# Both halves of a query unit next to each other in TensorE's order

**Profile.** One profiled execution on the slowest core, in us unless ns is written; L12 is line 12 of the kernel. 1 busy time (PEld: TensorE's weight loads), 2 busy tenths in 40 slices (PEclk: granted clock), 3 DMA queues, 4 the chain that ended last, 5 costly groups with the idle time before them and its releaser, 6 DMA issues. The chain is left out here.

```text
span 2307.3 us, 30885 instructions
## 1 busy us (share of the span) xinstructions
PE 2109.2 (91%) x10478; PEld 1448.5 (63%) x10479; DVE 1350.7 (59%) x2685; ACT 903.0 (39%) x1478; POOL 173.5 (8%) x205
## 2 busy tenths in 40 slices
PE   3457999999999999999999999966999999999998
PEld 1246666687666687666687666655875444444786
DVE  4735677776778776778776776665332222222466
ACT  2214555544655534565534555421112222222211
POOL 0300000000000000000000000014430000000354
PEclk9758999999999999999999999988999999999999
DMA  5124110125111025111024101035862222222576
GB/s 132 49 80 155 56 55 19 55 74 158 53 56 48 27 83 164 38 55 55 25 86 156 56 19 37 26 139 188 288 222 85 91 91 91 91 91 91 178 228 196
DMA packets 139071, 224.14 MB, mean 97 GB/s; under 512 B 19136, under 2 KB 68928, under 8 KB 136912
## 3 DMA queue, kind: packets, MB, share of 16 engines
q1 hardware_dynamic: 122256, 185.65, 24.8%
q0 software_dynamic: 10240, 33.56, 4.5%
q10 hardware_dynamic: 6464, 3.46, 0.6%
HBM read 142.87 MB, written 79.77 MB: 96 GB/s over the span
## 5 line engine op out<-in xcount | busy, mean ns | idle before, releaser
L876 PE MATMUL psV<-E,V 128*128 128x512 f32 (+3 forms) x1536 | 554.3, 494 | 0.0
L1094 DVE TENSOR_TENSOR E<-E,EB 128x1024 f32<-128x1024 f32 (+3 forms) x384 | 355.1, 955 | 113.0 <-ACT E L660 110.7
L660 ACT ACTIVATE E<-psS,negc 128x1024 f32<-128x1024 f32 (+1 forms) x320 | 323.5, 1022 | 196.9 <-PE psS L853 195.2
L876 PEld LDWEIGHTS psV<-E,V 128*128 128x128 f32 x1536 | 264.7, 190 | 181.3 <-issue 133.1
L1864 DVE TENSOR_TENSOR m_lh<-m_G,m_lh 128x256 f32<-128x256 f32 (+1 forms) x104 | 52.7, 507 | 357.8 <-ACT m_lh L1659 357.8
L1740 PE MATMUL m_G<-m_wgu,m_late 128*128 x576 | 259.1, 592 | 0.0
L853 PE MATMUL psS<-QT,KT 64*128 64x512 f32 (+3 forms) x2304 | 254.9, 358 | 0.9 <-ACT E L660 0.9
L853 PEld LDWEIGHTS psS<-QT,KT 64*128 64x128 f32 x2304 | 185.2, 186 | 63.6 <-issue 30.8
L1659 ACT ACTIVATE m_lh<-m_G 128x256 f32<-128x256 f32 (+1 forms) x104 | 46.7, 449 | 392.7 <-PE m_G L1740 216.5
L899 PE MATMUL psQ<-Wst,xnTh 128*128 128x256 f32 x896 | 186.9, 307 | 6.0 <-issue 5.2
L1740 PEld LDWEIGHTS m_G<-m_wgu,m_late 128*128 128x128 f32 x576 | 103.9, 190 | 103.3 <-issue 103.3
(11 more groups left out here) (310 smaller groups left out, 3457.8 us busy)
## 6 DMA issues: line engine op xcount, KB each, us to landing
EB<-bias_rows SPq DMA_DIRECT2D x32, 1024.0 KB, 5.6
sorted_rows<-zero SPq DMA_DIRECT2D x4, 4608.0 KB, 22.6
m_xq<-sorted_rows SPq DMA_DIRECT2D x72, 256.0 KB, 2.7
expert_rows<-m_yo SPq DMA_DIRECT2D x72, 256.0 KB, 2.0
Wst<-wq_parts SPq DMA_DIRECT2D x16, 1024.0 KB, 7.7
xtok<-in_x SPq DMA_DIRECT2D x8, 1024.0 KB, 8.6
xt<-in_x SPq DMA_DIRECT2D x32, 256.0 KB, 2.8
x_rows<-y SPq DMA_DIRECT2D x32, 256.0 KB, 2.0
```

Source lines behind the costliest of these rows:

```text
L660: act.activation(E[:, F % 4, :, 0:w], psS[F % 2][:, :, 0:w], ACT.Exp, bias=sb["negc"][:]).then_inc(e["exp_made"], 1)
L876: ins = pe.matmul(psV[:, h, q - 512 * c:q - 512 * c + w], V3[:, j, DH * (1 - h):DH * (3 - h)], E[:, F % 4, h, at:at + w], start=False, sto ...
L1094: ins = dve.tensor_tensor(E[:, F % 4, :, at:at + w], E[:, F % 4, :, at:at + w], EB[n % 2][:, :, q - P * j:q - P * j + w], ALU.mult)
```

**Old kernel.**

- median of 3 runs: 2315.57 us
- profiled execution: 2309.07 us, span 2307.3 us
- TensorE (PE) busy: 2109.2 us (91%)
- VectorE (DVE) busy: 1350.7 us (59%)
- ScalarE (ACT) busy: 903.0 us (39%)
- granted TensorE clock, mean: 0.964
- query matmuls (L899), xnTh / xnTl operands: 186.9 / 126.8 us busy

**Computes.**

```python
# attention block (B, S, D = 4, 1024, 512; 16 heads of 64, one shared k/v head)
xn = ln(x, g_norm)
q = l2norm((xn @ Wq) per head) * q_scale;  k, v = split(xn @ Wkv);  k = l2norm(k) * k_scale
k, v = concat(null_k, k), concat(null_v, v)
attn = softmax(causal(q @ k.T * 8 + rel_pos_bias))
x = x + ln((attn @ v) @ Wout, g_out)
# then a block of 8 experts (top 2) with a shared expert
x = x + moe(x, cond_64)
```

**Patch.** The second half of units 0 to 3 (Qb) stands right behind the first half (Qa). Qb of unit 0 goes from "mid" of iteration 2 to "pre" of iteration 1, of unit 1 from "end" of 4 to "end" of 3, of unit 2 from "pre" of 6 to "end" of 5, of unit 3 from "end" of 8 to "mid" of 7. Nothing else moves; ScalarE's and VectorE's tables are the same.

```diff
-PE_Q = {(1, "pre"): (("Qa", 0),), (1, "mid"): (("TQo", 0),), (2, "mid"): (("TQo", 1), ("Qb", 0)), (3, "end"): (("Qa", 1),),
-        (4, "end"): (("Qb", 1),), (5, "end"): (("Qa", 2),), (6, "pre"): (("Qb", 2),), (7, "mid"): (("Qa", 3),),
-        (8, "end"): (("TQe", 0), ("Qb", 3)), (9, "end"): (("TQe", 1),)}
+PE_Q = {(1, "pre"): (("Qa", 0), ("Qb", 0)), (1, "mid"): (("TQo", 0),), (2, "mid"): (("TQo", 1),), (3, "end"): (("Qa", 1), ("Qb", 1)),
+        (5, "end"): (("Qa", 2), ("Qb", 2)), (7, "mid"): (("Qa", 3), ("Qb", 3)), (8, "end"): (("TQe", 0),), (9, "end"): (("TQe", 1),)}
```

**Effect.** New time over old: 1.0113, so slower.

The changed kernel takes 2340.77 us (median of 4 runs, 2337.6 to 2348.63); the kernel before took 2314.79 us beside it (median of 4). The ratio is 1.0113, with a 95% interval of 1.0079 to 1.0146: 18 to 34 us slower. The profiled execution of the changed kernel was its slowest, 2348.63 us, with a mean granted clock of 0.959 where before's had 0.964.

What follows compares the result with a forecast made beforehand. TensorE was taken to bound the attention, so the time moves by what its idle time does. Lost cover 13, window's end 8 and a gain of 3 sum to 18 us slower, so 2333 us, range 2320 to 2348.

Steps and rivals of the forecast that it cites:

- The price of that wait: Iteration 2, values waiting for the copy of psV: without Qb of unit 0 TensorE idles 1.09 us, 12 x 1.09 = 13 us.
- The end of the window: Iteration 8 without Qb of unit 3: TensorE's wait before the null column's transposes grows about 0.7 us, 12 x 0.7 = 8 us.
- The forecast's way to a faster kernel: Window's end: VectorE's backlog freed, waits vanish, iteration-2 wait absorbed; 18 us gained, 2298 us; faster by over 0.3%: chance 0.10.
- The small gain that was put against it: Moving Qb of units 1 and 2: possible qn wait in iteration 7 against saved matmul-kind switches, taken as -3 us.
- a forecast of 11 us: For unit 3's halves alone together: longer waits of TQe and the null column's transposes at window's end, 12 x 0.9 = 11 us.

**Why the forecast of a slower kernel was right, and where its sum was off.**

**The main cause.** The change took the query half Qb of unit 0 out of the place where TensorE had to wait anyway. In iteration 2 the values of a fill may start only when VectorE has copied psV out (1.39 us), and Qb ran on TensorE in that time. With the halves of unit 0 alone put together the kernel took 2326.11 us against 2307.08, and a window, from one head to the next, grew from 66.33 to 67.65 us, 1.32 us. All of it has arisen by the scores of iteration 3, 19.51 us after the window's head where they stood at 18.18. That is over half of the 2.30 us by which the same window of the full change grew, or 12 x 1.32 = 16 us of about 27 us (twelve windows of 2.2 to 2.3 us each); the measured median difference is 26 us (18 to 34). When eight transposes with no use were put into the gap, the window of the full change stayed at 68.63 us to the hundredth.

Nothing behind the blocked values used the gap either. In the changed kernel the values waited until 713.77 us; the first fill of the scores that come next in TensorE's order needed an exponential that had ended at 711.6 us, yet these scores began at 716.12. The Trainium skill ("TensorE: Matmul & The Clock Gate", "Step-by-step: what each phase is for") says that matmuls stay in program order and that only weight loads are pulled ahead; these rows agree with it. On such an engine the order of the program decides what covers a wait.

**The price of that wait was read too low.** The forecast took the 1.09 us of idle time that the same place shows in the windows without query work, 13 us in all; the twelve windows lost 16. A start-to-start distance prices it better: between the transpose and the values stood 1.87 us with the 1.5 us of Qb between them, and 1.69 us without, so taking the work out saved 0.18 us there. In its new place it cost nearly its full length, 1.44 us: the values of iteration 1 started 8.48 us after the window's head instead of 7.04. The idle time in the row begins at the modelled end of the transposes, 0.60 us after their start, though TensorE could have started other work sooner.

**The end of the window went as forecast.** The forecast was that without Qb of unit 3 TensorE reaches the end of the window 1.5 us sooner, the normalizing of that unit only 0.8 us sooner, and TensorE waits 0.7 us longer there. The chain from unit 3 to the null column's transposes became 0.83 us shorter, counted from the transpose that starts iteration 8's end (10.63 to 9.80 us). TensorE had about 1.4 us less to do there (0.53 us from that transpose to the scores, where 1.96 stood). The difference is 0.60 us a window in the full change (1.70 us behind the kernel before at the scores after that transpose, 2.30 at the next head), and the rows at the heads show 0.42 to 0.43 of it (1.41 to 1.83 and 0.61 to 1.04). The forecast's way to a faster kernel had the waits at the heads vanish; they grew. With unit 3 alone put together the window grew by only 0.26 us, because its second half, in its new place, covered what was left of another wait for a copy, about 0.3 us.

**The small gain that was put against it did not come.** The forecast let a new wait for the normalized unit and fewer switches between kinds of matmul cancel to a gain of 3 us. With units 1 and 2 alone put together the window grew by 0.34 us, some 3.5 us in all: the new wait, 0.37 us in the row ahead of unit 3, outweighs what the switches save (the values behind unit 2 come 0.06 us sooner, 39.93 us after the head instead of 39.99). In the full change the wait for qn also takes away what Qb of unit 3 could cover in iteration 7. The three parts measured alone sum to 1.32 + 0.26 + 0.34 = 1.92 us, and the full change costs 2.30; 0.28 of the 0.38 between them has arisen by the values of iteration 7 (3.19 us behind the kernel before, against 1.32 + 1.17 + 0.42).

So the sum was 13 + 8 - 3 = 18 us where the windows show about 27: 16 us for the cover, 7 for the end of the window and the remaining 4 for what was forecast as a gain of 3. The direction and its main reason were right; the size was short by a third.

**What is not the change's own wait.** The profiled execution of the changed kernel has a span 39.6 us longer. The twelve windows' waits make about 27 us of it; 2.5 us passed ahead of the first window, where the change does nothing (its head is at 208.14 us, before at 205.65); some 10 us more were lost in the first windows of the four batches, in each of which the low clock of TensorE was granted for 3.4 to 7 us longer than before. The head of the second batch's first window, in stretches (start and end; busy time and instructions of PE, PEld, DVE, ACT, POOL; granted clock; DMA share; GB/s), before and then after:

```profile
538.20:550.03 11.83, 10.83 (x74) 9.28 (x72) 8.70 (x22) 6.60 (x11) 0.00 (x0) 1.00 0.12 46
550.03:556.85 6.82, 6.82 (x45) 5.06 (x45) 2.73 (x7) 2.40 (x3) 0.00 (x0) 1.00 0.72 205
```

```profile
550.00:561.84 11.84, 10.83 (x74) 9.27 (x72) 8.72 (x22) 6.62 (x11) 0.00 (x0) 1.00 0.12 46
561.84:568.66 6.82, 6.82 (x35) 6.05 (x35) 2.63 (x6) 1.80 (x2) 0.00 (x0) 0.50 0.59 210
```

In the first stretch TensorE did the same work in both, 74 matmuls in 10.83 us of busy time with a wait of 1.0 us for the last tile of the batch before. Then 2.4 GHz were granted in one and 1.2 GHz in the other for 6.82 us, and 35 matmuls were begun there instead of 45. This window grew by 5.2 us, 74.75 to 79.98. What of that is the clock, the kernel with the eight added transposes shows: in its third batch the full clock was granted throughout, and the first window took 76.98 us, against 80.01 in the changed kernel and 74.74 before, so 2.2 us are the waits and 3.0 the clock. The profile of the changed kernel has such a stretch in every batch's first window, that of before in two of four. The other kernels had them in three or all four. Three more stretches, one in the changed kernel and two in the one with added transposes, began 0.2 to 1.1 us behind the lengthened waits (1.8 us) at the heads of fourth windows; they cost at most 0.7 us each. The stretches in the first windows come behind no wait that the change makes, since the instructions ahead are the same and only the time at which they run has moved, but they may well come with it; what decides which batches are hit stays open. By the mean clocks of the runs (0.959 to 0.963 after, 0.960 to 0.966 before) the clock is worth some microseconds in a total, which is why the prices above are taken from windows at the full clock.

**What to carry to other kernels.**

When an engine that is busy all the time runs a piece of work just ahead of an instruction that waits for another engine, that piece is free where it stands; moving it costs nearly its full length. Before regrouping work on such an engine, list for each place which wait it covers and how long that wait is from start to start, and move only pieces that cover nothing. Price a small edit by the length of one repeated window between two fixed instructions, where it can be read to 0.01 us, and not by the total alone.

**What was not expected of the hardware.**

The granted clock fell to 1.2 GHz at the heads of batches after no wait longer than 1.0 us, among transposes and matmuls with 8 columns, and not in every batch of one execution: of the second to the fourth batch, with the same instructions there, the kernel before lost it in the fourth alone and the changed kernel in all three. With the halves of unit 3 alone put together, most of a 9 us difference went with it (windows 3 us), and the total would have passed as proof of a forecast of 11 us.
